# A four-layer graph network: the ring is cleared beside the table's reload, SyncE stores the ranks, and the first attention layer takes its tiles in another order

## The chip, the cores and the metric

The program runs on one core of a Trainium2 chip. The metric is the device time of one execution in microseconds (us). The kernel before took 1046.01 us, the median of three runs (1043.44 to 1046.23).

The engines are called PE (TensorE), DVE (VectorE), ACT (ScalarE), POOL (GpSimd) and SP (SyncE). SP only issues transfers. POOL issues transfers too, and it alone issues the indirect ones, which take their row numbers from a table in SBUF.

## The reference

There are 4096 nodes with 256 features each. The adjacency matrix is symmetric, has its diagonal set, and holds on average about five neighbours per node. Each layer is added to its input and the sum is normalized:

```
x = layernorm(x + relu(concat(x@Ws+bs, (adj@x/deg)@Wn+bn) @ Wc + bc))   # layer 0: mean over the neighbours
x = layernorm(x + hard_attention(x, adj))    # layer 1: 8 heads, each takes its best neighbour's value / 8
x = layernorm(x + softmax_attention(x, adj) @ Wo + bo)                   # layer 2
x = layernorm(x + relu(x@w_self.T + (adj@x[:,0])[:,None] * w_neigh.sum(1)))   # layer 3
```

Only neighbours take part in the attention of layers 1 and 2, so only a few rows of keys and values are needed for each node.

## The kernel before, in words

Everything goes by tiles of 128 nodes, T = 32 of them. The phases follow each other in time like this.

**Layer 0 (0 to about 420 us).** PE multiplies the dense adjacency matrix (fp8, kept in SBUF as `adj8`, 32 tiles) with the projected features (line 495), one node tile per pass of a loop over `a`. Beside it PE and DVE extract a list of each node's neighbours. At pass `LISTED` = 26 the lists are complete; `classes` and `ranks` (DVE) then rank all nodes by degree, largest first. SP (`a_sync`) loads each tile's own inputs (`load_own`, line 351) and stores each tile's result row and its keys and values (`store`, lines 356 and 357). The stored rows form the array `rows1`: two rows of 528 floats per node, of which the last 16 floats of the first row hold the node's rank.

**The table (line 310 to 325).** POOL waits for the ranks, stores them into that side column with one transfer (L310), scatters the 32 tiles of neighbour lists into a table sorted by rank with 32 indirect transfers (L314), reloads the sorted table into SBUF with one transfer (L318), and waits for both the ranks' transfer and the reload (`tab_in` 32). Then `clear` waits for the last product of layer 0 and zeroes with two memsets the space in which gathered rows will land: six tiles of `adj8` (L323, 6144 floats per partition) and half of the region that held layer 0's features (L324, 4096 floats). DVE zeroes the other half at its end of layer 0 (L805). The space must be zero because a missing neighbour's gather writes nothing. POOL then waits for DVE's memset (`cleared` 2) and for all of SP's stores (`st_out`).

**Layer 1 (`first_layer`).** Nodes now go by rank, so that tile t needs `CAPS[t]` neighbour rows per node: 15, 8, 8, 7, 7, 6, 6, 6, five times 5, six times 4, seven times 3, four times 2, two times 1. For each tile POOL issues one gather of the nodes' own rows (and own keys) and `CAPS[t]` gathers of neighbour rows, all on line 1136: 175 in all. They land in a ring of 27 rows and a spare ring in the cleared `adj8`; `placed2` decides where, and gives for each tile the last earlier tile whose sum must be finished (`summed`) before its space is overwritten. POOL also stays at most four tiles ahead of DVE's first product (`multiplied`, `LANES` = 4).

For each tile, PE turns the own rows (L1246) and projects the query (`ask`, L1252); DVE multiplies keys by the query (`product`, L1334), reduces (L1377), finds each head's maximum, and multiplies the values by the 0/1 choice (L1396, "picked"); PE sums the picked rows (`total`, L1224 and L1226); DVE takes the moments (L1339, L1343) and, for tiles in pairs, the inverse root with ACT's square root (L1282) and Newton's step (L1357 to L1365); ACT normalizes into `x2b` (L1289); SP stores it (L1193). A later stage turns the result (`turn`, L1234), projects it for layer 2 (`project`, L1240), and SP stores that too (L1196). PE's order in pass t is: turn_own(t+1), project(t-4), ask(t+1), total(t), turn(t-3). ACT's: own_turned(t+1), then in odd passes root and normalize of tiles t-3 and t-2, then query2(t-4), turned(t-3).

**Layer 2 (`second_layer`).** POOL first waits until all 32 tiles of x2 are stored, then issues 143 gathers of x2 rows (L1136 again, "s_region<-x"), 32 scatters of the results (L1455) and six mask loads.

**Layer 3** starts when all engines have met after layer 2 (line 1637), and is the last 104 us.

Of the kernel before, what the change touches and what calls it, by code (L numbers as in the profile page):

```python
# [96 lines left out]
SPARE1 = SPARED * N // 4  # L97
PLACE1 = placed2([(c + 2) * ROW for c in CAPS], RING1, SPARE1)
PLACE2 = placed([c + 1 for c in CAPS], RING2)
# [33 lines left out]
def build_program(nc, dram, out):  # L133

    with ExitStack() as ctx:
# [150 lines left out]
        def a_gpsimd(pool):  # L286
            def load(t):
                if t >= 4:
                    pool.wait_ge(adj_in[t % 4], 16 * (t // 4))
                    pool.wait_ge(s["words_done"], t - 3)  # L290
                if t == XT0:
                    pool.wait_ge(s["z_done"], PAIRS)
                pool.dma_start(adj8[:, t, :, :].rearrange("p c i -> p (c i)"), dram["adj_tiles"][t]).then_inc(adj_in[t % 4], 16)  # L293

            pool.wait_ge(s["xs_in2"], 16)
            load(0)
            pool.wait_ge(s["xs_in3"], 16)
            for t in range(1, 4):
                load(t)
            for z in range(1, PAIRS, 2):  # L300
                pool.wait_ge(s["z_rest"], z + 1)
                pool.tensor_scalar(xp[:, 2 * z:2 * z + 2, D:2 * D], zr[z % 4].rearrange("p (c d) -> p c d", d=D), LOW, None,
                                   ALU.mult).then_inc(s["low_odd"], 1)
            for t in range(4, T):
                load(t)


            pool.wait_ge(s["ranked"], 2)
            side = rows1.rearrange("(t p two) w -> p t two w", p=P, two=2)[:, :, 0:1, 2 * D:ROW]
            pool.dma_start(side.rearrange("p t a o -> p t (a o)"), listf[:, :, :]).then_inc(s["tab_in"], 16)  # L310

        def make_table(pool):
# [5 lines left out]
            pool.dma_start(tabw[:, 0:T, :], table.rearrange("(t p) n -> p t n", p=P)).then_inc(s["tab_in"], 16)  # L318
            pool.wait_ge(s["tab_in"], 32)

        def clear(pool):
            pool.wait_ge(s["agg_done"], T)
            pool.memset(adj8[:, T - SPARED:T, :, :].rearrange("p t c i -> p (t c i)").bitcast(F32), 0.0)  # L323
            pool.memset(carve(CLEAR, CLEAR), 0.0).then_inc(s["cleared"], 1)  # L324
            pool.wait_ge(s["cleared"], 2)
            for u in range(2):
                pool.wait_ge(st_out[u], 32 * (T // 2))

        def a_sync(sp):
# [23 lines left out]
            def store(t):  # L353
# [3 lines left out]
                sp.dma_start(rows(kv1, t)[:, 0:2 * D], row1[t % 2][:, D:3 * D]).then_inc(st_out[t % 2], 16)  # L357

            load_own(0)
            load_own(1)  # L360
# [5 lines left out]
            sp.dma_start(wq1, dram["WQ1T"].rearrange("(k p) n -> p k n", p=P)).then_inc(s["w1_in"], 16)  # L366
            for a in range(T + 2):
                if 1 <= a < T - 1:
                    load_own(a + 1)
                if a >= 2:  # L370
                    store(a - 2)
# [202 lines left out]
        def a_vector(dve):  # L574
# [229 lines left out]
            post(T - 1)  # L804
            dve.memset(carve(0, CLEAR), 0.0).then_inc(s["cleared"], 1)  # L805

# [343 lines left out]
        def first_layer():  # L1150
# [26 lines left out]
            def block_of(t):  # L1177
                at, n = PLACE1[t][0], (CAPS[t] + 1) * ROW
                return ring_at(at + n, D), ring_at(at, n).rearrange("p (s n) -> p s n", n=ROW)
# [7 lines left out]
            def sync(sp):  # L1187
                sp.wait_ge(s["kv_done"], T)
                load_pair(sp, S, "WQ2", "WK2")
                for t in range(T + 2):  # L1190
                    if t < T:
                        sp.wait_ge(S["x_ready"], t + 1)
                        sp.dma_start(x2[t * P:(t + 1) * P, :], x2b[t % XB]).then_inc(S[X_OUT[t % XB]], 16)  # L1193
                    if t >= 2:
                        sp.wait_ge(S["q2_ready"], t - 1)
                        sp.dma_start(q2[(t - 2) * P:(t - 1) * P, :], qo[(t - 2) % QB]).then_inc(S["q_out%d" % ((t - 2) % QB)], 16)  # L1196
                for k in range(XB):
# [4 lines left out]
            def gpsimd(pool):  # L1202
                for t in range(T):
# [6 lines left out]
                    pool.sem_inc(paced, 1)  # L1210
                    gather(pool, ring_at(at + CAPS[t] * ROW, WHOLE), own1, tabw[:, t, 2 * SLOTS:2 * SLOTS + 1], N - 1, lane(S, "own_in", t), False)
                    for k in range(CAPS[t]):
                        gather(pool, block[:, k, :], rows1, tabw[:, t, k:k + 1], 2 * N - 1, lane(S, "kv_in", t), True)

            def tensor(pe):
                multiply_pair(pe, S, 2)

                def total(t):
# [5 lines left out]
                    pe.matmul(bank, ident, x, start=True, stop=False)  # L1224
                    for k in range(CAPS[t] + 1):
                        mm = pe.matmul(bank, ident, block[:, k, D:2 * D], start=False, stop=(k == CAPS[t]))  # L1226
                    mm.then_inc(S["summed"], 1)
# [29 lines left out]
                for t in range(T + 4):  # L1257
                    if t + 1 < T:
                        assert PLACE1[t + 1][1] is None or PLACE1[t + 1][1] < t
                        turn_own(t + 1)  # L1260
                    if t >= 4:
                        project(t - 4)
                    if t + 1 < T:
                        ask(t + 1)
                    if t < T:
                        total(t)
                    if 3 <= t < T + 3:
                        turn(t - 3)

            def scalar(act):  # L1270
# [46 lines left out]
            def vector(dve):  # L1317
                front, back = Steps(dve, S["front"], 0, paced), Steps(dve, S["back"], 0, paced)
                dve.wait_ge(s["tab_in"], 32)
                front(dve.tensor_scalar(negb[:, :, 0:SLOTS - 1], tabf[:, :, SLOTS + 1:2 * SLOTS], beb[:, 0:1], None, ALU.add))  # L1320
# [7 lines left out]
                def product(t):  # L1328
                    n = CAPS[t] + 1
                    keys = block_of(t)[1][:, :, 0:D]  # L1330
                    q = asked(t).rearrange("p (o n) -> p o n", o=1).to_broadcast([P, n, D])
                    dve.wait_ge(lane(S, "kv_in", t), landed(t, lambda v: CAPS[v]))
                    dve.wait_ge(S["queried"], t + 1)
# [33 lines left out]
                def body(t):  # L1367
                    tail, paired = t >= 2, t >= 3 and t % 2
                    n = CAPS[t] + 1
                    block = block_of(t)[1]  # L1370
# [9 lines left out]
                    front.wait()  # L1380
                    front(dve.tensor_tensor(lg3, lg3, negb[:, t, 0:n].rearrange("p (s o) -> p s o", o=1).to_broadcast([P, n, H]), ALU.add))
                    if paired:
# [3 lines left out]
                    if paired:  # L1386
# [3 lines left out]

                    front(dve.scalar_tensor_tensor(out=tabw[:, t, 0:n - 1], in0=tabf[:, t, SLOTS + 1:SLOTS + n], scalar=-1.0e-24,
                                             in1=block[:, 0:n - 1, 2 * D:2 * D + 1].rearrange("p s o -> p (s o)"),
# [244 lines left out]
        with nc.Block() as block:  # L1637
            @block.gpsimd
            def _(pool):
# [6 lines left out]
                with pool.Else():  # L1646
                    pool.sem_inc(u3["mask_in"], 16 * SPARED)
                    pool.wait_ge(s["tab_in"], 16)
                    meet(pool, 1)
# [350 lines left out]
```

## Time and profile before

| | us |
|---|---|
| median of three runs | 1046.01 |
| the profiled execution | 1049.03 |
| its span, first to last instruction | 1047.2 |
| POOL busy | 435.6 |
| PE busy | 801.8 |
| DVE busy | 692.3 |
| ACT busy | 338.7 |
| first gather of layer 1 starts | 431.49 |
| first gather of layer 2 starts | 688.55 |

Busy times are sums over the whole span. POOL's rows are issue times: the transfer itself runs on the DMA engines and lands some microseconds later. In the views, a bracket behind a row gives how long the engine sat idle before it and what ended that; "issue" there means that nothing the profile shows was waited for. The profiled execution has 1.8 us outside its span.

### The profile page before, as it was taken

Reading aid. Unit: us, or ns where it says so; the run is one execution under the profiler, and the core shown is the slowest. Engines: PE = TensorE matmul, PEld = TensorE weight load, DVE = VectorE, ACT = ScalarE, POOL = GpSimd, SP = SyncE. Lnnn points to the kernel's source line nnn. Section 1 sums busy time; section 2 is a strip of 40 time slices with the busy share of each in tenths; the row PEclk is TensorE's granted clock in tenths of the full one; section 3 lists DMA queues with packets and bytes.
Section 4 is the critical chain, followed back from the end, with each engine's and each line's share of the span. In section 5 each row is a group of like instructions: output and inputs, shape, how many; then the busy total and the mean of one; then the engine's idle time right before and its main releaser. Section 6 shows DMA issues by size and latency. Waiting matters only on the chain. (4 is left out here: it accounts for less than half of the span.)

```text
span 1047.2 us, 14762 instructions
## 1 busy us (share of the span) xinstructions
PE 801.8 (77%) x4416; PEld 530.0 (51%) x4416; DVE 692.3 (66%) x2178; ACT 338.7 (32%) x938; POOL 435.6 (42%) x436
## 2 busy tenths in 40 slices
PE   6979999999999997227787889845666677643884
PEld 5735555555555453116665667624444445432763
DVE  4687778888888833367888899804654556741475
ACT  0513333234332343000112223324443444421375
POOL 1400000000000066777777777257777777730000
PEclk9989999999999998559899999967888988986987
DMA  8666787867873132556888989543479644415012
GB/s 282 68 71 114 120 136 119 135 129 126 128 128 87 62 114 90 152 168 197 243 267 270 279 296 299 171 144 115 120 140 178 162 133 151 137 50 183 1 66 95
DMA packets 77950, 155.15 MB, mean 148 GB/s; under 512 B 13041, under 2 KB 41715, under 8 KB 77872
## 3 DMA queue, kind: packets, MB, share of 16 engines
q0 software_dynamic: 31200, 95.35, 43.8%
q1 hardware_dynamic: 46672, 58.87, 16.3%
q8 instruction: 35, 0.57, 0.2%
q14 instruction: 43, 0.35, 0.1%
HBM read 184.28 MB, written 34.77 MB: 209 GB/s over the span
## 5 line engine op out<-in xcount | busy, mean ns | idle before, releaser
L495 PE MATMUL ps<-s_region,s_adj 128*128 128x512 f16 x1024 | 244.2, 382 | 0.0
L1136 POOL DMA_INDIRECT s_region<-x,s_region x143 | 150.2, 1050 | 69.4 <-issue 42.4
L495 PEld LDWEIGHTS ps<-s_region,s_adj 128*128 128x128 fp8e4 x1024 | 98.4, 98 | 115.3 <-issue 20.4
L1490 PE MATMUL ps<-s_region,s_cf 128*128 128x256 f32 x350 | 104.0, 457 | 63.5 <-ACT s_region L1522 63.5
L1136 POOL DMA_INDIRECT s_region<-rows,s_region x133 | 133.6, 1004 | 43.4 <-issue 40.3
L1548 DVE CUSTOM_DVE_ANT_0 ps<-s_region 128x256 f32<-128x256 f32 x175 | 69.0, 457 | 104.3 <-DMA s_region<-x,s_region 103.9
L293 POOL DMA_DIRECT2D s_adj<-in_adj_tiles x32 | 17.4, 543 | 263.2 <-PE ps L422 233.5
L1490 PEld LDWEIGHTS ps<-s_region,s_cf 128*128 128x128 f32 x350 | 75.9, 228 | 90.3 <-ACT s_region L1522 62.7
L1522 ACT ACTIVATE s_region<-s_region 128x256 f32<-128x256 f32 x175 | 73.3, 496 | 1.0
L1226 PE MATMUL ps<-s_region,s_cf 128*128 128x256 f32 x266 | 68.6, 412 | 0.0
L1334 DVE TENSOR_TENSOR s_region<-s_region,ps 128x1280 f32<-128x1280 f32 (+8 forms) x24 | 39.1, 1631 | 39.0 <-DMA s_region<-rows,s_region 36.8
L1226 PEld LDWEIGHTS ps<-s_region,s_cf 128*128 128x128 f32 x266 | 55.9, 210 | 9.3
L536 ACT ACTIVATE s_stat<-s_stat 128x1 f32<-128x1 f32 x32 | 6.5, 203 | 151.6 <-DVE s_stat L739 151.6
L1759 PE MATMUL ps<-s_weights,s_region 128*128 128x256 f32 x128 | 40.7, 447 | 11.2 <-ACT s_region L1806 10.6
L1502 PE MATMUL ps<-s_weights,s_region 128*128 128x256 f32 x128 | 36.5, 408 | 15.1 <-ACT s_region L1526 15.1
L1136 POOL DMA_INDIRECT s_adj<-rows,s_region x42 | 42.2, 1004 | 12.8 <-issue 12.5
L526 ACT ACTIVATE s_region<-ps,s_rdeg 128x256 f32<-128x256 f32 x32 | 15.2, 474 | 76.8 <-issue 62.5
L1396 DVE TENSOR_TENSOR s_region<-s_region,ps 128x1280 f32<-128x1280 f32 (+8 forms) x24 | 39.2, 1632 | 0.8
L1455 POOL DMA_INDIRECT yst<-s_region x32 | 32.9, 1028 | 15.8 <-issue 7.9
L1377 DVE TENSOR_REDUCE s_region<-s_region 128x40 f32<-128x1280 f32 (+8 forms) x24 | 38.7, 1614 | 0.1
L1296 ACT ACTIVATE s_comb<-ps 128x256 f32<-128x256 f32 x32 | 12.3, 384 | 78.6 <-PE ps L1234 74.2
L1224 PE MATMUL ps<-s_region,s_cf 128*128 128x256 f32 x48 | 17.1, 439 | 26.8 <-DVE s_region L1396 26.7
(243 smaller groups left out, 1588.3 us busy)
## 6 DMA issues: line engine op xcount, KB each, us to landing
s_adj<-in_adj_tiles POOLq DMA_DIRECT2D x38, 512.0 KB, 8.7
rows<-s_region SPq DMA_DIRECT2D x32, 264.0 KB, 2.5
s_region<-in_xx SPq DMA_DIRECT2D x32, 256.0 KB, 5.5
rows<-s_region SPq DMA_DIRECT2D x32, 256.0 KB, 3.2
s_region<-yst SPq DMA_DIRECT2D x4, 1032.0 KB, 9.2
s_adj<-in_xT SPq DMA_DIRECT2D x4, 1024.0 KB, 9.2
x<-s_comb SPq DMA_DIRECT2D x32, 128.0 KB, 4.2
q<-s_weights SPq DMA_DIRECT2D x32, 128.0 KB, 4.5
```

The lines of the kernel that those rows point to most:

```text
L495: mm = pe.matmul(BANK_A[a % 2], adj8[:, a, c, :], xp[:, c, :], start=(c == 0), stop=(c == T - 1))
L1136: pool.indirect_dma_start(out=out_ap, out_offset=None, in_=src, in_offset=bass.IndirectOffsetOnAxis(ap=idx, axis=0), bounds_check=last, oo ...
L1226: mm = pe.matmul(bank, ident, block[:, k, D:2 * D], start=False, stop=(k == CAPS[t]))
L1334: dve.tensor_tensor(keys, keys, q, ALU.mult).then_inc(S["multiplied"], 1)
L1377: front(dve.tensor_reduce(lg3, block[:, :, 0:D].rearrange("p s (h n) -> p s h n", n=HD), AX.X, ALU.add))
L1396: dve.tensor_tensor(values, values, pk3.rearrange("p s (h o) -> p s h o", o=1).to_broadcast([P, n, H, HD]), ALU.mult).then_inc(S["picked"], 1)
L1455: pool.indirect_dma_start(out=yst, out_offset=bass.IndirectOffsetOnAxis(ap=tabw[:, t, 2 * SLOTS:2 * SLOTS + 1], axis=0), in_=y2[t % YB], i ...
L1490: mm = pe.matmul(bank, ident, block[:, k, :], start=(k == 0), stop=(k == CAPS[t]))
L1502: mm = pe.matmul(ps[:, 2, 0:D], turnt[:, k * P:(k + 1) * P], both2[k], start=(k == 0), stop=(k == KD - 1))
L1522: act.activation(block[:, k, :], block[:, k, :], ACT.Copy, scale=p[:, k:k + 1]).then_inc(S["weighed"], 1)
L1548: ins = dve.tensor_tensor_reduce(spare, block[:, k, :], qb[t % LANES], 1.0, 0.0, ALU.mult, ALU.add, lg[t % 2][:, k:k + 1])
L1759: mm = pe.matmul(bank, x3T[v][:, k * P:(k + 1) * P], w3s[:, k, :], start=(k == 0), stop=(k == KD - 1))
```

## The change

- The ranks' transfer leaves POOL. SP issues it (`side_ranks`) in pass `LISTED + 3` = 29 of its layer-0 loop, ahead of `load_own(30)`, on a semaphore of its own (`side_out`).
- POOL no longer waits for the table's reload before it clears. It issues the reload, zeroes its six tiles of `adj8`, and only then waits for the reload and for `side_out`. Its second memset is gone; DVE's memset covers both halves (8192 floats per partition in place of 4096).
- Layer 1 takes the tiles in `ORDER1`: 0, 1, 2, 26, 3, 27, 4, 28, 5, 29, 6, 30, 7, 31, 8 to 25. In neighbour rows: 15, 8, 8, 2, 7, 2, 7, 2, 6, 2, 6, 1, 6, 1, then 5 x5, 4 x6, 3 x7. The ring's placement is computed for this order. Layer 2's order stays.
- At the end of layer 1, PE does `project` of pass 31 after `total(31)`, and ACT does the last pair's root and normalization in pass 32 ahead of its other work there, where it was in pass 33.

```diff
-PLACE1 = placed2([(c + 2) * ROW for c in CAPS], RING1, SPARE1)
+ORDER1 = [0, 1, 2, 26, 3, 27, 4, 28, 5, 29, 6, 30, 7, 31] + list(range(8, 26))
+CAPS1 = [CAPS[o] for o in ORDER1]
+PLACE1 = placed2([(c + 2) * ROW for c in CAPS1], RING1, SPARE1)
...
             pool.wait_ge(s["ranked"], 2)
-            side = rows1.rearrange("(t p two) w -> p t two w", p=P, two=2)[:, :, 0:1, 2 * D:ROW]
-            pool.dma_start(side.rearrange("p t a o -> p t (a o)"), listf[:, :, :]).then_inc(s["tab_in"], 16)
...
             pool.dma_start(tabw[:, 0:T, :], table.rearrange("(t p) n -> p t n", p=P)).then_inc(s["tab_in"], 16)
-            pool.wait_ge(s["tab_in"], 32)
...
-            pool.memset(adj8[:, T - SPARED:T, :, :].rearrange("p t c i -> p (t c i)").bitcast(F32), 0.0)
-            pool.memset(carve(CLEAR, CLEAR), 0.0).then_inc(s["cleared"], 1)
+            pool.memset(adj8[:, T - SPARED:T, :, :].rearrange("p t c i -> p (t c i)").bitcast(F32), 0.0).then_inc(s["cleared"], 1)
+            pool.wait_ge(s["tab_in"], 16)
+            pool.wait_ge(s["side_out"], 16)
...
+            def side_ranks():
+                sp.wait_ge(s["ranked"], 2)
+                side = rows1.rearrange("(t p two) w -> p t two w", p=P, two=2)[:, :, 0:1, 2 * D:ROW]
+                sp.dma_start(side.rearrange("p t a o -> p t (a o)"), listf[:, :, :]).then_inc(s["side_out"], 16)
...
             for a in range(T + 2):
+                if a == LISTED + 3:
+                    side_ranks()
...
-            dve.memset(carve(0, CLEAR), 0.0).then_inc(s["cleared"], 1)
+            dve.memset(carve(0, 2 * CLEAR), 0.0).then_inc(s["cleared"], 1)
...
-                    gather(pool, ring_at(at + CAPS[t] * ROW, WHOLE), own1, tabw[:, t, 2 * SLOTS:2 * SLOTS + 1], N - 1, lane(S, "own_in", t), False)
-                    for k in range(CAPS[t]):
-                        gather(pool, block[:, k, :], rows1, tabw[:, t, k:k + 1], 2 * N - 1, lane(S, "kv_in", t), True)
+                    gather(pool, ring_at(at + CAPS1[t] * ROW, WHOLE), own1, tabw[:, ORDER1[t], 2 * SLOTS:2 * SLOTS + 1], N - 1, lane(S, "own_in", t), False)
+                    for k in range(CAPS1[t]):
+                        gather(pool, block[:, k, :], rows1, tabw[:, ORDER1[t], k:k + 1], 2 * N - 1, lane(S, "kv_in", t), True)
...
-                    if t >= 4:
+                    if 4 <= t != T - 1:
                         project(t - 4)
...
                         total(t)
+                    if t == T - 1:
+                        project(t - 4)
...
-                    if t % 2 and 3 <= t <= T + 1:
-                        root(t - 3)
-                        normalize(t - 3)
-                        normalize(t - 2)
+                    if t % 2 and 3 <= t < T or t == T:
+                        last = t - 2 if t == T else t - 3
+                        root(last)
+                        normalize(last)
+                        normalize(last + 1)
```

## Rows read from the trace of the kernel before

**Rows 1.** POOL's waits: engine, line, waited for, total us, times, longest.
```profile
POOL s_region L1136 <- DMA x<-s_comb: 26.2, 1, 26.2
```

**Rows 2.** POOL's timeline, 366 to 432: start, duration, engine, line, operation [idle before].
```profile
369.60 1.72 POOL L310 DMA_DIRECT2D rows<-s_listf  x1 [58.12 <-DVEq L781]
371.63 1.05 POOL L314 DMA_INDIRECT table<-s_region,s_rank  x1 [0.31 <-issue]
...
414.53 1.76 POOL L318 DMA_DIRECT2D s_region<-table  x1 [2.25 <-issue]
421.54 5.22 POOL L323 MEMSET s_adj<- 128x6144 f32 x1 [5.25 <-DMA s_region<-table]
...
431.49 1.10 POOL L1136 DMA_INDIRECT s_region<-rows,s_region  x1 [1.02 <-issue]
```

**Rows 3.** DVE's timeline, 411 to 425.
```profile
411.95 3.47 DVE L805 MEMSET s_region<- 128x4096 f32 x1 [0.80 <-issue]
421.52 5.50 DVE L1320 TENSOR_SCALAR s_listf<-s_region,s_beb 128x480 f32<-128x480 f32 x1 [6.09 <-DMA s_region<-table]
```

**Rows 4.** SP's timeline, 372 to 426.
```profile
377.98 0.34 SPq L351 DMA_DIRECT2D s_region<-in_xx  x1
...
420.16 0.43 SPq L357 DMA_DIRECT2D rows<-s_region  x1
```

**Rows 5.** SP's waits.
```profile
SPq L1617 <- DMA rows<-s_region: 2.3, 1, 2.3
```

**Rows 6.** POOL's timeline, 478 to 662: gathers of layer 1.
```profile
478.17 1.02 POOL L1136 DMA_INDIRECT s_region<-rows,s_region  x1 [2.46 <-PE ps L1226]
...
640.42 1.00 POOL L1136 DMA_INDIRECT s_adj<-rows,s_region  x1 [0.30 <-issue]
...
661.40 1.00 POOL L1136 DMA_INDIRECT s_region<-rows,s_region  x1 [0.30 <-issue]
```

**Rows 7.** Stages of layer 1: busy us (instructions) of each engine, granted clock, DMA share, GB/s.
```profile
478.00:560.00 82.00, 63.97 (x254) 50.37 (x255) 68.17 (x109) 13.05 (x35) 62.94 (x63) 0.90 0.80 246
620.00:662.00 42.00, 39.45 (x186) 31.52 (x184) 39.95 (x105) 13.75 (x39) 32.26 (x33) 1.00 0.93 305
```

**Rows 8.** DVE's timeline in layer 1: products (L1334) and picks (L1396).
```profile
500.29 2.29 DVE L1334 TENSOR_TENSOR s_region<-s_region,ps 128x2048 f32<-128x2048 f32 x1 [0.22 <-DMA s_region<-rows,s_region]
...
506.04 2.29 DVE L1396 TENSOR_TENSOR s_region<-s_region,ps 128x2048 f32<-128x2048 f32 x1
...
646.04 1.22 DVE L1334 TENSOR_TENSOR s_adj<-s_adj,ps 128x1024 f32<-128x1024 f32 x1
...
649.64 1.22 DVE L1396 TENSOR_TENSOR s_adj<-s_adj,ps 128x1024 f32<-128x1024 f32 x1
...
651.64 0.95 DVE L1334 TENSOR_TENSOR s_region<-s_region,ps 128x768 f32<-128x768 f32 x1
...
674.54 0.69 DVE L1334 TENSOR_TENSOR s_region<-s_region,ps 128x512 f32<-128x512 f32 x1 [1.51 <-PE ps L1252]
```

**Rows 9.** PE's timeline in layer 1: query projections (L1252) and sums (L1224, L1226).
```profile
458.14 2.07 PE L1252 MATMUL ps<-s_weights 128*128 128x256 f32 x4 [0.47 <-ACT s_weights L1278]
...
508.38 0.70 PE L1224 MATMUL ps<-s_region,s_cf 128*128 128x256 f32 x2 [0.91 <-DVE s_region L1396]
...
514.43 1.03 PE L1252 MATMUL ps<-s_weights 128*128 128x256 f32 x4
...
651.05 0.59 PE L1224 MATMUL ps<-s_adj,s_cf 128*128 128x256 f32 x2
651.48 1.89 PE L1226 MATMUL ps<-s_adj,s_cf 128*128 128x256 f32 x8
```

**Rows 10.** Timeline of ACT, SP and POOL at the end of layer 1.
```profile
683.21 0.20 ACT L1282 ACTIVATE s_region<-s_region 128x2 f32<-128x2 f32 x1
...
684.42 1.02 ACT L1289 ACTIVATE s_comb<-ps,s_region 128x256 f32<-128x256 f32 x2 [1.02 <-DVE s_region L1365]
...
...
685.85 0.45 SPq L1193 DMA_DIRECT2D x<-s_comb  x1
```

More of the change, by code:

```diff
@@ L1177, in block_of @@
             def block_of(t):
-                at, n = PLACE1[t][0], (CAPS[t] + 1) * ROW
+                at, n = PLACE1[t][0], (CAPS1[t] + 1) * ROW
                 return ring_at(at + n, D), ring_at(at, n).rearrange("p (s n) -> p s n", n=ROW)
@@ L1192, in sync @@
                         sp.wait_ge(S["x_ready"], t + 1)
-                        sp.dma_start(x2[t * P:(t + 1) * P, :], x2b[t % XB]).then_inc(S[X_OUT[t % XB]], 16)
+                        sp.dma_start(rows(x2, ORDER1[t]), x2b[t % XB]).then_inc(S[X_OUT[t % XB]], 16)
                     if t >= 2:
                         sp.wait_ge(S["q2_ready"], t - 1)
-                        sp.dma_start(q2[(t - 2) * P:(t - 1) * P, :], qo[(t - 2) % QB]).then_inc(S["q_out%d" % ((t - 2) % QB)], 16)
+                        sp.dma_start(rows(q2, ORDER1[t - 2]), qo[(t - 2) % QB]).then_inc(S["q_out%d" % ((t - 2) % QB)], 16)
                 for k in range(XB):
@@ L1224, in total @@
                     pe.matmul(bank, ident, x, start=True, stop=False)
-                    for k in range(CAPS[t] + 1):
-                        mm = pe.matmul(bank, ident, block[:, k, D:2 * D], start=False, stop=(k == CAPS[t]))
+                    for k in range(CAPS1[t] + 1):
+                        mm = pe.matmul(bank, ident, block[:, k, D:2 * D], start=False, stop=(k == CAPS1[t]))
                     mm.then_inc(S["summed"], 1)
@@ L1318, in vector @@
                 front, back = Steps(dve, S["front"], 0, paced), Steps(dve, S["back"], 0, paced)
-                dve.wait_ge(s["tab_in"], 32)
+                dve.wait_ge(s["tab_in"], 16)
+                dve.wait_ge(s["side_out"], 16)
                 front(dve.tensor_scalar(negb[:, :, 0:SLOTS - 1], tabf[:, :, SLOTS + 1:2 * SLOTS], beb[:, 0:1], None, ALU.add))
@@ L1328, in product @@
                 def product(t):
-                    n = CAPS[t] + 1
+                    n = CAPS1[t] + 1
                     keys = block_of(t)[1][:, :, 0:D]
                     q = asked(t).rearrange("p (o n) -> p o n", o=1).to_broadcast([P, n, D])
-                    dve.wait_ge(lane(S, "kv_in", t), landed(t, lambda v: CAPS[v]))
+                    dve.wait_ge(lane(S, "kv_in", t), landed(t, lambda v: CAPS1[v]))
                     dve.wait_ge(S["queried"], t + 1)
@@ L1368, in body @@
                     tail, paired = t >= 2, t >= 3 and t % 2
-                    n = CAPS[t] + 1
+                    n = CAPS1[t] + 1
                     block = block_of(t)[1]
@@ L1380, in body @@
                     front.wait()
-                    front(dve.tensor_tensor(lg3, lg3, negb[:, t, 0:n].rearrange("p (s o) -> p s o", o=1).to_broadcast([P, n, H]), ALU.add))
+                    front(dve.tensor_tensor(lg3, lg3, negb[:, ORDER1[t], 0:n].rearrange("p (s o) -> p s o", o=1).to_broadcast([P, n, H]), ALU.add))
                     if paired:
@@ L1389, in body @@
                     front(dve.tensor_tensor(pk3, lg3, l_max.rearrange("p (o h) -> p o h", o=1).to_broadcast([P, n, H]), ALU.is_equal))
-                    front(dve.scalar_tensor_tensor(out=tabw[:, t, 0:n - 1], in0=tabf[:, t, SLOTS + 1:SLOTS + n], scalar=-1.0e-24,
+                    front(dve.scalar_tensor_tensor(out=tabw[:, ORDER1[t], 0:n - 1], in0=tabf[:, ORDER1[t], SLOTS + 1:SLOTS + n], scalar=-1.0e-24,
                                              in1=block[:, 0:n - 1, 2 * D:2 * D + 1].rearrange("p s o -> p (s o)"),
@@ L1647, in _ @@
                     pool.sem_inc(u3["mask_in"], 16 * SPARED)
-                    pool.wait_ge(s["tab_in"], 16)
+                    pool.wait_ge(s["side_out"], 16)
                     meet(pool, 1)
```

## The prediction

> **What bounds the kernel now.** I read the engines' waits first, because busy shares average over four layers. POOL's waits in layers 1 and 2 hold one long one: 26.2 us ahead of layer 2's first gather, for the stores of x2 [rows 1]. Otherwise POOL issues layer 1's gathers without a pause: from 478.17 to 661.40 there are 141, so 140 steps, 183.23 / 140 = 1.31 us each [rows 6]. Only one other wait is there, 2.46 us ahead of the fourth tile, for PE's sum of the first, whose ring space it takes [rows 6]. PE and DVE are well filled (64 and 68 of 82 us, later 39 and 40 of 42) [rows 7], but up to the last dozen tiles they wait for rows to land. So the end is set by POOL's chain: ranks, scatters, reload, clearing, 175 gathers, the tail of layer 1, then layer 2's gathers. Whatever shortens a link of it moves the end one for one, and I look at two links: 369.6 to 431.49, and 662.4 to 688.55.
>
> The sums are made in the profiled execution (1049.03 us: span 1047.2 and 1.8 outside). It is 3.0 above the median of 1046.01; I subtract the same gain from either.
>
> **The front, POOL's part.** The ranks' transfer held POOL from 369.60 to 371.63 [rows 2]: minus 2.03 us. All 32 scatters and their completion move up by that, so the reload is issued at 414.53 - 2.03 = 412.50 and POOL is free again 1.76 later, at 414.26. The `adj8` memset (5.22) then ends at 419.5. The reload landed 7.0 us after its start (421.54 - 414.53 [rows 2]), so now at 419.5 as well. The second memset is gone from POOL. These edits alone would put the clear's end at 419.5 in place of 430.47, which is 431.49 less the 1.02 us of idle time before it [rows 2].
>
> **The front, DVE's part.** Its memset doubles: 411.95 + 2 x 3.47 = 418.9 [rows 3]. It comes after DVE's last work for layer 0, and DVE's next (L1320) needs the reload anyway. The Trainium skill, "VectorE: DVE Perf Modes", section on zero memsets, says that a memset takes one cycle per element whatever the type; by its 0.96 GHz the memset would end at an estimated 420.5. The row (0.85 ns per element) is what I use, and either end lies ahead of the next step.
>
> **The front, what is late next.** POOL also waits for SP's last stores. They depend on PE, DVE and ACT finishing tile 31 of layer 0, not on POOL: issued at 420.16 for 0.43, then 2.3 us until landed [rows 4, 5], so 422.9. This wait was hidden before (POOL cleared until 430.47) and becomes the binding one. From the clear's end to the first gather took 1.02 us [rows 2]; I keep that. First gather at 422.9 + 1.0 = 423.9 in place of 431.49: **minus 7.6 us**. If it were not for the stores, 419.5 + 1.0 would give 11.0; that is the far end. The near end is a clash of the two memsets (first rival).
>
> **The ranks on SP.** SP gets there after the stores at about 376.3, long after the ranks (369.6), and issues one transfer in many 64-byte pieces. Queued behind it is `load_own(30)` at 377.98 [rows 4]. Its data is read a whole pass of PE (about 10 us) later, so even the 6.6 us that this transfer took to land from POOL's queue hides; its own use is at 420. At zero cost, or at worst the full 6.6 us less the pass's cover, still zero.
>
> **The first layer's gathers.** Their number is the same, 175, and so is POOL's pitch. Does the order add waits? Running `placed2` by hand for the new sizes: tile 3 needs the sum of tile 0, as before (the 2.46 us stay); tile 8 needs that of tile 4; 10 of 5, 12 of 6, 14 of 8, 18 of 14. What limits the sums is a chain through PE: from picked(t) PE does total(t), turn, turn_own, project and ask(t+2), and only then can product(t+2) start. At 7 neighbours this took 508.38 to 515.46 less 0.54 of waiting for a DMA, 6.5 us [rows 9]. The DVE part from product to picked is 500.29 to 508.33, 8.0, with 8 rows (7 neighbours and the own one), and 646.04 to 650.86, 4.8, with 4 [rows 8]: so 0.8 us per row and 1.6 fixed, and 0.8 more in every second tile for Newton's step (650.86 to 651.64). With large tiles all along the two overlap. With a small tile between (3 rows, 4.0 + 0.8), DVE has only 4.8 us of work in those 6.5 and waits: a pair large + small takes 6.5 + 8.0 = 14.5 where POOL needs 11 x 1.31 = 14.4; at 6+2, 13.4 against 13.1; at 6+1 (twice), 13.4 against 11.8. The lag grows by some 4 us over the pairs. Following it tile by tile, in times of the kernel before, sum 4 is done at 508.4 and POOL wants tile 8 at 510.8; sum 14 is done at 576 and POOL wants tile 18 at 578.8. Both hold, by 2 us. Then come 5 and 4 neighbours, by the same formula 6.8 and 6.0 us of DVE (Newton's half counted) against 7.8 and 6.5 of POOL, and the lag is gone before the last seven tiles. So I take no new wait on POOL: zero, with 0 to 4 us as bounds.
>
> **The tail.** Before, the last six tiles were the smallest. POOL needed 3 and 2 gathers, 3.9 and 2.6 us, for each, DVE by the formula 4.4 and 3.6, so it fell behind: the last product started 674.54 - 661.40 = 13.1 us after the last gather [rows 6, 8]. With 3 neighbours POOL and DVE both need 5.2, and DVE was 5.6 behind at the last such tile (640.42 to 646.04 [rows 6, 8]); I take 5.9. The last product then starts at 667.3: minus 7.2. After it the work is longer, since the tile is larger. Product to picked 4.8 (646.04 to 650.86 [rows 8]), sum 2.3 (651.05 to 653.37 [rows 9]): 674.4. Then, by PE's and ACT's new order, project(27), query2(27), turn(28) and turned(28) follow one another, of which I count 1.0 (like the query projection [rows 9]), 0.5, 0.4 and 0.5, because ACT has query2(27) and turned(28) ahead of the root: 676.8. DVE's moments are ready before that (675.6). Root to normalization 1.2, as 683.21 to 684.42 [rows 10]: 678.0. Before SP stores the last x2 it stores query2(28), which ACT makes only after the two normalizations: 1.0 [rows 10] + 0.4, then 0.5 of issue: 679.9. From the last store's issue to layer 2's first gather 2.7 us passed (685.85 [rows 10] to 688.55, which is 662.40 and the wait of rows 1): 682.6 in place of 688.55. **Minus 6.0 us**; bounds 4 (lag of 7.5) and 7.5 (lag of 5).
>
> **Layer 2 and after.** Its own weights and rows are loaded by SP after the last q2 store. They come some 8 us after the first gather in place of 6.3, and the first score needs 15 gathers to land, some 20 us: covered.
>
> **Sum.** 7.6 + 6.0 = 13.6. 1049.03 - 13.6 = 1035.4 for an execution like the profiled one; 1046.01 - 13.6 = **1032.4 us** against the median. All times below are on the median's scale.
>
> **Rivals.**
> 1. *The two memsets exclude each other.* For it: DVE's L1320, 480 elements, took 5.50 us exactly while POOL's 5.22 us memset ran [rows 2, 3]. So one engine can hold the other off for a whole instruction. Against it: DVE's memset did not stretch POOL's issue of the reload, 1.76 beside 1.72 for L310 [rows 2]. If it holds, POOL's memset waits for DVE's to 418.9, ends at 424.1, first gather 425.1: gain 6.4 + 6.0, 1033.6 us. The Trainium skill, "SBUF — State Buffer", section on the two sides of SBUF, has an exclusive lock for whichever starts first, but says elsewhere on the page that an instruction of VectorE with at most one SBUF input outside the two-port modes does not contend. By that rule nothing is lost here; the L1320 row agrees with the first half, and no row of this trace shows two memsets together.
> 2. *The alternation costs POOL a few microseconds.* The two margins of 2 us above are small, and one slower landing uses them up. Price: 3 to 4 us: 1036 us.
> 3. *The alternation costs more than everything gained: slower.* The place is the five large-small pairs, the mechanism PE's chain between picks, the price its clock. The query projection took 2.07 us at the lower level (1.2 GHz) and 1.03 at the upper (2.4 GHz) [rows 9]. At the lower level PE's 6.1 us of that chain double, a pair takes 20.7 us instead of 14.4, and POOL stalls 6.3 per pair. Three pairs at that level, less the 2 us of margin, cost 17 and give 1049 us; all five give about 1063. It decides from two to three pairs on. For it: new idle time in PE right after a stretch at a low clock. Against it: this stretch had a granted clock of 0.90 [rows 7], and PE's work in it is no less.
> 4. *Only the front is gained*, since the new last tiles land late (the DMA engines were 0.93 busy at the end [rows 7]): 1046.01 - 7.6 = 1038.4.
>
> **How the numbers follow.** Forecast 0.62, rival 1 0.10, rival 2 0.15, rival 3 0.05, rival 4 0.05, something unseen 0.03. The forecast's own bounds run from the best tail (minus 1.5) and scatter of the median itself (about 2 us) to 1034.5. The range reaches from 1028.5 to 1038, which takes in rivals 1 and 2 and most of 4's neighbourhood. What a measurement of this kernel tells from no change is about 0.3%, 3.1 us. All but rivals 3 and the unseen are faster by more: faster 0.92, same 0.03, slower 0.05.
>
> **What would show it.** Right: the first gather of layer 1 at about 424 with a wait for SP's stores (or no visible releaser) before it; POOL's memset of 5.2 beside DVE's of 6.9; one gap of about 2.5 us at the fourth tile and no other in layer 1; the wait ahead of layer 2's first gather 20 us in place of 26.2; 251 to 252 us later the end of POOL's layer 2, unchanged. Wrong: POOL's memset of 9 us or starting at 419 (rival 1); gaps ahead of gathers released by PE's sums near tiles 8 or 18 (rival 2); a granted clock well under 0.9 between 470 and 550 (rival 3); a wait of 26 us left (rival 4). If the stores had landed well before 422.9, the front would gain more than I say.

## The result and the profile after

The changed kernel took 1040.65 us, the median of 9 runs (1038.64 to 1042.42); its runs stand to those of the kernel before as 0.9945 [0.993, 0.9961]. That is 5.4 us of the 1046.01, where 13.6 were forecast: 1040.65 lies outside the range that ended at 1038. A second set gave 0.9976 [0.9958, 0.9995]: a gain of 2.5 us, and anything from 0.5 to 4.4. The two intervals overlap only at their edges.

The profiled execution took 1038.64 us (span 1036.9), the fastest of its nine, while the profiled one of before (1049.03) lay 3.0 above its median. Their difference of 10.4 us flatters the change, and I use the two traces for places, not for the total.

POOL's timeline after, from the reload to the first gather (line numbers past 360 have moved by 9 or so; L1145 was L1136):
```profile
413.12 1.76 POOL L320 DMA_DIRECT2D s_region<-table  x1 [1.47 <-DMA table<-s_region,s_rank]
414.87 5.24 POOL L324 MEMSET s_adj<- 128x6144 f32 x1
423.24 1.09 POOL L1145 DMA_INDIRECT s_region<-rows,s_region  x1 [3.13 <-issue]
```
These answer to [rows 2]. The `adj8` memset follows the reload at once, the second memset is gone, and the first gather starts at 423.24 in place of 431.49. POOL now sits idle for 3.13 us ahead of it. DVE's timeline beside it:
```profile
412.48 6.88 DVE L814 MEMSET s_region<- 128x8192 f32 x1 [1.65 <-issue]
419.90 0.47 DVE L1333 TENSOR_SCALAR s_listf<-s_region,s_beb 128x480 f32<-128x480 f32 x1 [0.54 <-DMA s_region<-table]
```
The two memsets ran side by side from 414.87 to 419.36 at full length (6.88 us for twice the 3.47, and 5.24 beside 5.22 [rows 2, 3]): rival 1 is out. The Trainium skill, "SBUF — State Buffer", section "Who interferes with whom", had said so for VectorE instructions with at most one SBUF input and outside the two-port modes, and here the trace agrees for a memset, which has no input. SP's timeline, from the ranks' transfer on:
```profile
376.06 0.46 SPq L364 DMA_DIRECT2D rows<-s_listf  x1
377.66 2.10 SPq L353 DMA_DIRECT2D s_region<-in_xx  x1
...
419.83 0.43 SPq L359 DMA_DIRECT2D rows<-s_region  x1
```
and SP's waits (total, times, longest):
```profile
SPq L1630 <- DMA rows<-s_region: 1.9, 1, 1.9
```
The last store was issued at 419.83 + 0.43 and landed 1.9 later, at 422.2. The first gather came 1.1 after that: the wait named in the prediction as the new binding one. POOL's row does not name it ("issue"), but in all ten traces with the new front the first gather starts 3.40 to 3.42 us after the start of that last store's issue, while in the two traces of the kernel before it was 11.33 and 11.18.

POOL's timeline in layer 1 and behind it:
```profile
470.09 1.01 POOL L1145 DMA_INDIRECT s_region<-rows,s_region  x1 [2.73 <-PE ps L1235]
...
503.11 1.01 POOL L1145 DMA_INDIRECT s_region<-rows,s_region  x1 [0.67 <-issue]
...
574.50 1.02 POOL L1145 DMA_INDIRECT s_region<-rows,s_region  x1 [3.81 <-PE ps L1235]
575.83 0.99 POOL L1145 DMA_INDIRECT s_region<-rows,s_region  x1 [0.30 <-issue]
577.94 1.00 POOL L1145 DMA_INDIRECT s_region<-rows,s_region  x1 [1.12 <-issue]
...
657.62 1.00 POOL L1145 DMA_INDIRECT s_adj<-rows,s_region  x1 [0.30 <-issue]
678.97 0.99 POOL L1145 DMA_INDIRECT s_region<-x,s_region  x1 [20.34 <-DMA x<-s_comb]
```
The first wait answers to the one in [rows 6], the last to [rows 1]. New are 3.81 us at tile 18, ended by a sum of PE, 1.12 just behind, and 0.67 at 503. By the marks of POOL's chain, the two profiled executions compare like this (us; the tail is POOL's wait ahead of layer 2's first gather):

| | first gather | layer 1, first to last gather | tail | layer 2's first gather |
|---|---|---|---|---|
| before | 431.49 | 229.91 | 26.15 | 688.55 |
| after | 423.24 | 234.38 | 20.34 | 678.97 |
| forecast change | -7.6 | 0 | -6.0 | -13.6 |
| measured change | -8.25 | +4.47 | -5.81 | -9.58 |

Front and tail came as forecast; the middle did not.

What PE did there, its timeline from 491 to 514. The trace has two records for each of these fp32 matmuls, and a sum is called here by the records of its second row: the "sum of 16" below is x16, behind the x2 of the nodes' own rows.
```profile
491.51 1.03 PE L1261 MATMUL ps<-s_weights 128*128 128x256 f32 x4
496.32 0.70 PE L1233 MATMUL ps<-s_region,s_cf 128*128 128x256 f32 x2 [3.79 <-DVE s_region L1409]
496.86 5.30 PE L1235 MATMUL ps<-s_region,s_cf 128*128 128x256 f32 x16
...
513.04 1.22 PE L1233 MATMUL ps<-s_region,s_cf 128*128 128x256 f32 x2 [3.78 <-DVE s_region L1409]
514.06 5.68 PE L1235 MATMUL ps<-s_region,s_cf 128*128 128x256 f32 x16
```
and the windows of these stretches (the column after POOL is the granted clock, 1.00 for 2.4 GHz):
```profile
486.00:496.00 10.00, 5.81 (x28) 4.35 (x26) 8.53 (x14) 2.54 (x7) 7.78 (x8) 1.00 0.89 279
496.00:502.00 6.00, 5.67 (x18) 4.66 (x19) 4.06 (x12) 0.00 (x0) 4.57 (x5) 0.72 0.65 180
513.00:519.50 6.50, 6.46 (x18) 5.30 (x19) 3.73 (x11) 0.00 (x0) 4.98 (x6) 0.60 0.76 236
```
After its query projection PE has nothing to do until DVE's pick, 3.8 us later, and the sum of 16 then takes 5.3 to 5.7 us. The mean clocks of 0.72 and 0.60 mix the two levels. In windows of half a microsecond the granted clock is still 1.00 when the first of the two sums begins, 0.50 (1.2 GHz) from 498.0 to 501.0, inside the sum, and 1.00 again from 501.5; around the second it is 0.50 from 511.5 to 518.0. DVE's next product stands behind it:
```profile
504.96 2.29 DVE L1347 TENSOR_TENSOR s_region<-s_region,ps 128x2048 f32<-128x2048 f32 x1 [0.81 <-PE ps L1261]
```
Not rows on their way ended its wait, but the query projection, which PE issues behind the sum. This explanation is tested below. That the kernel before already had the slow kind is in PE's timeline of before, in rows that the prediction did not show:
```profile
499.19 1.22 PE L1224 MATMUL ps<-s_region,s_cf 128*128 128x256 f32 x2 [2.99 <-DVE s_region L1396]
500.20 4.58 PE L1226 MATMUL ps<-s_region,s_cf 128*128 128x256 f32 x16
...
508.92 3.62 PE L1226 MATMUL ps<-s_region,s_cf 128*128 128x256 f32 x16
...
535.53 0.70 PE L1224 MATMUL ps<-s_region,s_cf 128*128 128x256 f32 x2 [1.97 <-DVE s_region L1396]
536.07 4.87 PE L1226 MATMUL ps<-s_region,s_cf 128*128 128x256 f32 x14
```
4.58 us after 2.99 of idleness, where the sum that I had taken from [rows 9], 3.62 us long, stood behind 0.91; and a sum of 14 took 4.87 after 1.97, against 3.19 for the fast kind. But there a slow sum held up nothing, for DVE's products waited for rows to land (DVE's timeline of before):
```profile
536.79 1.75 DVE L1334 TENSOR_TENSOR s_region<-s_region,ps 128x1536 f32<-128x1536 f32 x1 [0.46 <-DMA s_region<-rows,s_region]
...
545.77 1.75 DVE L1334 TENSOR_TENSOR s_region<-s_region,ps 128x1536 f32<-128x1536 f32 x1 [2.61 <-DMA s_region<-rows,s_region]
```
So the slow sums are not new with this change. New is that DVE's large products wait for PE.

### The profile page after: what moved, and what is told of

It reads as the page before. It is cut to its first block and busy times, and to the rows that moved or that the text cites. A ratio compares the mean times of both kernels' runs of the same rounds, so it can differ in the third digit from the quotient of the medians.

```text
span 1036.9 us, 14763 instructions
## 1 busy us (share of the span) xinstructions
PE 801.8 (77%) x4416; PEld 530.2 (51%) x4416; DVE 688.7 (66%) x2178; ACT 336.5 (32%) x938; POOL 428.1 (41%) x434
## 5 line engine op out<-in xcount | busy, mean ns | idle before, releaser
L1145 POOL DMA_INDIRECT s_region<-x,s_region x143 | 148.7, 1040 | 63.7 <-issue 42.7
L1145 POOL DMA_INDIRECT s_region<-rows,s_region x134 | 134.2, 1001 | 50.8 <-issue 43.3
L316 POOL DMA_INDIRECT table<-s_region,s_rank x32 | 31.4, 981 | 69.1 <-issue 69.1
L1347 DVE TENSOR_TENSOR s_region<-s_region,ps 128x1024 f32<-128x1024 f32 (+8 forms) x23 | 39.2, 1706 | 27.7 <-DMA s_region<-rows,s_region 23.4
L1145 POOL DMA_INDIRECT s_adj<-rows,s_region x41 | 41.0, 1001 | 12.5 <-issue 11.9
L1409 DVE TENSOR_TENSOR s_region<-s_region,ps 128x1024 f32<-128x1024 f32 (+8 forms) x23 | 39.3, 1708 | 0.8
```

The lines of the kernel that those rows point to most:

```text
L316: pool.indirect_dma_start(out=table, out_offset=bass.IndirectOffsetOnAxis(ap=rank[:, t:t + 1], axis=0), in_=tabw[:, t, :], in_offset=None) ...
L1145: pool.indirect_dma_start(out=out_ap, out_offset=None, in_=src, in_offset=bass.IndirectOffsetOnAxis(ap=idx, axis=0), bounds_check=last, oo ...
L1347: dve.tensor_tensor(keys, keys, q, ALU.mult).then_inc(S["multiplied"], 1)
L1409: dve.tensor_tensor(values, values, pk3.rearrange("p s (h o) -> p s h o", o=1).to_broadcast([P, n, H, HD]), ALU.mult).then_inc(S["picked"], 1)
```

## The experiments

Theory C is: the alternation leaves PE idle ahead of each large sum, its clock falls, the sum ends late, and the query projection and next product with it, until POOL waits for sum 14. Its rivals, as each set of expectations words them, leave out the clock, or put the loss elsewhere.

**The two halves and both again.** First, the change split in two, each half on the kernel before.

`front_only`: the ranks on SP and the new clearing, with the old order and the old end (cut; here and below the edit is given against the changed kernel).
```diff
-ORDER1 = [0, 1, 2, 26, 3, 27, 4, 28, 5, 29, 6, 30, 7, 31] + list(range(8, 26))
-CAPS1 = [CAPS[o] for o in ORDER1]
-PLACE1 = placed2([(c + 2) * ROW for c in CAPS1], RING1, SPARE1)
+PLACE1 = placed2([(c + 2) * ROW for c in CAPS], RING1, SPARE1)
```


> Only the front of the change: ranks stored by SP, one memset on POOL beside the reload, DVE's memset doubled; tile order as before. Theory A (each part moves POOL's chain one for one, and the rest of the program passes it on): first gather near 423.5, front gain 7.6 to 8.3, ratio about 0.9925 (1038 where before is 1046). Theory B (the front's gain is partly taken back downstream, or the earlier first gather meets something slower): first gather still near 423.5, but the ratio is 0.995 or more. By the profiled pair alone (8.25 us earlier) nothing tells the two apart.

Measured: 1036.53 us (6 runs), ratio 0.9921 [0.9894, 0.9949], which is 8.3 us (5.3 to 11.1). First gather 419.62, layer 1's issue (first to last gather) 229.37, tail 26.18. The front alone is worth more than the whole change was in the same rounds (`after_again` below).

`order_only`: the reverse, the new order and new end with the old front (cut).
```diff
+            side = rows1.rearrange("(t p two) w -> p t two w", p=P, two=2)[:, :, 0:1, 2 * D:ROW]
+            pool.dma_start(side.rearrange("p t a o -> p t (a o)"), listf[:, :, :]).then_inc(s["tab_in"], 16)
...
-            dve.memset(carve(0, 2 * CLEAR), 0.0).then_inc(s["cleared"], 1)
+            dve.memset(carve(0, CLEAR), 0.0).then_inc(s["cleared"], 1)
```


> Only the new tile order with its placement and the end's reordering of PE and ACT; the front as before. Theory A: tail minus 5.8 to 6.0, less 3.5 us of new gaps in POOL's issue at tiles 16 and 18 as in the profile of the changed kernel: net minus 2.3, ratio 0.998. Theory C (the alternation costs more in a typical execution than in the profiled one, since PE's clock level varies): ratio 1.000 to 1.005, with gaps released by PE's sums of 4 us and more. The prediction's own sum would be minus 6, ratio 0.994.

Measured: 1046.74 us (12 runs), ratio 1.0016 [0.9996, 1.0037]: nothing gained. Against the two traces of the kernel before (tail 26.2 and 25.7, issue 229.91 and 229.55) the tail of 20.72 is 5.0 to 5.4 shorter, and layer 1's issue of 237.35 is 7.4 to 7.8 longer, with this wait at tile 18:
```profile
584.20 1.01 POOL L1140 DMA_INDIRECT s_region<-rows,s_region  x1 [6.65 <-PE ps L1230]
```
So the order pays for its tail in the middle, and within the interval all of the change's net gain is the front's.

`after_again` and `before_again`: both kernels unchanged, on the same chip.

> The changed kernel once more, for a second profile and for the sum of the parts on the same chip. If the parts add, its ratio is the product of the two others. Theory A: 0.9905 (minus 10). Theory C: 0.994 to 0.995 as measured before, and the second profile has larger gaps than 3.8 and 1.1 us in POOL's issue at the middle of layer 1.

> The kernel before once more, for a second profile. The first profiled execution was 1049.0, 3 us over the median of 1046.0. If that surplus sits in one stage, this profile (near 1046 by chance) shows it there: layer 2's stretch of 246.5 us or the end of 112 us is then about 3 us shorter, while the front and layer 1 keep 431.5 and 230.9.

Measured: 1041.97 us (12 runs), ratio 0.9976 [0.9958, 0.9995], and 1042.89 us in the one run of before. The product of the two halves' ratios is 0.9937, below this interval, but the interval of that product reaches into it. In the trace of `after_again` layer 1's issue took 239.23, since four of its six large sums were slow and not two: PE's timeline, first and last of the four,
```profile
494.38 1.22 PE L1233 MATMUL ps<-s_region,s_cf 128*128 128x256 f32 x2 [3.79 <-DVE s_region L1409]
495.39 5.70 PE L1235 MATMUL ps<-s_region,s_cf 128*128 128x256 f32 x16
...
571.12 1.10 PE L1233 MATMUL ps<-s_region,s_cf 128*128 128x256 f32 x2 [2.55 <-DVE s_region L1409]
572.01 4.09 PE L1235 MATMUL ps<-s_region,s_cf 128*128 128x256 f32 x12
```
and POOL waited 6.67 us at tile 18. Which sums are hit varies from execution to execution. The first scatter came at 368.47 here and at 370.81 in `after`; over the traces with the new front it moves by 3.7 us, so that only differences behind layer 0 are compared.

**Is it the clock?** `warm` keeps PE busy with work whose result nobody reads, 20 identity matmuls ahead of each of the six large sums.
```diff
+                    if t in (4, 6, 8, 10, 12, 14):
+                        for _ in range(20):
+                            pe.matmul(ps[:, 1, D:D + P], ident, ident, start=True, stop=True)
                     if t < T:
                         total(t)
```


> The changed kernel with 20 products of the identity by itself (128 columns, into an unused half of a bank; about 0.11 us each, 2.2 us) put on PE ahead of the sums of tiles 4, 6, 8, 10, 12 and 14, inside waits of 2.5 to 3.8 us. Theory C (the alternation leaves PE idle just ahead of each large sum, its clock is then granted at the lower level for part of that sum, the picks fall behind, and POOL waits at tiles 8, 16, 17 and 18): the sums of 16 and 14 products take 3.6 and 3.2 us instead of 5.3 to 5.7, product 14 starts 4 us or more sooner, POOL's gaps after the first shrink from 8 to at most 1.5 us, ratio 0.991 (minus 9) beside 0.9976 and 0.9945 of the changed kernel. Theory D (the chain of PE and DVE is too long at any clock, and the clock is a detail): gaps of 4 us or more stay, ratio 0.995 or more.

Measured: 1038.15 us (6 runs), ratio 0.9938 [0.9918, 0.9958]. The clock was held, 1.00 from 486 to 580, and all six sums ran at full speed. Yet POOL waited 5.72 us at tile 18, between the 3.81 and 6.67 of the changed kernel. PE's timeline tells why:
```profile
520.78 4.63 PE L1276 MATMUL ps<-s_cf 128*128 128x128 f32 x40
525.25 0.60 PE L1233 MATMUL ps<-s_region,s_cf 128*128 128x256 f32 x2
525.68 3.19 PE L1235 MATMUL ps<-s_region,s_cf 128*128 128x256 f32 x14
```
The 20 dummies took 4.63 us, twice the 2.2 that I had expected. DVE's pick for this sum (521.82, 2.02 long) was ready at 523.84, so that the row of 14 could have started some 0.6 later as in `warm_fit` below, at 524.4; it had to wait for the dummies: 1.3 us lost here, 0.4 to 1.6 at the other five by the same reckoning. This run could not tell the theories apart; it had replaced one delay by another.

`warm_fit` repeats it with few enough dummies that they end before the pick (edit against `warm`).
```diff
-                        for _ in range(20):
+                        for _ in range({4: 14, 6: 14, 8: 10, 10: 10, 12: 12, 14: 8}[t]):
```


> The changed kernel plus dummy matmuls (identity by identity, 8 to 14 at a time, about 0.23 us each) on PE ahead of the sums of tiles 4, 6, 8, 10, 12 and 14, now few enough to end before DVE's pick arrives: 14, 14, 10, 10, 12, 8 of them, 3.2, 3.2, 2.3, 2.3, 2.8, 1.9 us where PE idled 3.8, 3.8, 3.0, 3.0, 3.4, 2.6. Theory C (chain through PE at full clock is itself about as long as POOL's pace, and the lower clock adds its part on top): granted clock 1.00 from 486 to 560, all six sums at 3.6 / 3.2 / 2.8 us, sum 14 about 144 us after the first gather (147.6 and 151.1 in the two runs of the changed kernel, 149.4 with the overlong dummies), POOL's wait at tile 18 down from 3.8 and 6.7 to 0.5 to 1.5 us, first-layer issue 230.5 to 231.5, tail 20: median about 1036, ratio 0.991 to 0.993. Theory D (the clock plays no part in what POOL waits for): the wait at tile 18 stays at 4 us or more and the ratio is 0.995 or higher.

Measured: ratio 0.9874 [0.9834, 0.9914], median 1035.13 us (4 runs, and 1045.35 for the kernel before in these rounds, so that the two medians stand as 0.9902). PE's timeline, sums of tiles 4, 6 and 14:
```profile
495.52 0.70 PE L1233 MATMUL ps<-s_region,s_cf 128*128 128x256 f32 x2 [0.66 <-DVE s_region L1412]
496.06 3.62 PE L1235 MATMUL ps<-s_region,s_cf 128*128 128x256 f32 x16
...
511.10 3.62 PE L1235 MATMUL ps<-s_region,s_cf 128*128 128x256 f32 x16
...
565.78 2.75 PE L1235 MATMUL ps<-s_region,s_cf 128*128 128x256 f32 x12
```
its windows,
```profile
486.00:503.00 17.00, 15.63 (x86) 13.61 (x87) 13.91 (x31) 4.34 (x13) 13.01 (x13) 1.00 0.82 254
503.00:520.00 17.00, 15.57 (x89) 13.30 (x88) 14.44 (x28) 3.70 (x11) 12.99 (x13) 1.00 0.88 271
```
and all that is left of POOL's wait at tile 18:
```profile
572.91 0.99 POOL L1145 DMA_INDIRECT s_region<-rows,s_region  x1 [0.77 <-issue]
```
Layer 1's issue took 230.25, 4.1 less than in `after`. The chain from sum 4 to sum 14 took 565.78 - 496.06 = 69.7 us, against 73.9 (570.81 - 496.86) in `after` and 76.6 in `after_again`: the slow sums' 4.2 and 6.9 us. Nothing but the filling of idle time was added, and the wait went: with this order, the clock is what makes POOL wait. The chain was timed in one trace with the fitting dummies. Part of the gain was given back at the end, where the last sum in this execution was itself slow (x8 in 3.58 us, 1.89 in `after`) and the tail 22.04, 1.7 longer.

**Other orders.** They change only the list `ORDER1`; in neighbour rows per tile each is given behind its name.

`smalls_mid` (15 8 8 7 7 6 6 6, then 2 2 2 2 1 1, then 5 x5, 4 x6, 3 x7):
```diff
-ORDER1 = [0, 1, 2, 26, 3, 27, 4, 28, 5, 29, 6, 30, 7, 31] + list(range(8, 26))
+ORDER1 = list(range(8)) + list(range(26, 32)) + list(range(8, 26))
```


> The changed kernel with the six small tiles in one row after the eight largest: 15, 8, 8, 7, 7, 6, 6, 6, then 2 2 2 2 1 1, then 5 x5, 4 x6, 3 x7. No large and small tile alternate, so large sums lie beside the next tile's products as before the change. Theory C: no gap released by a sum in the middle; one wait of 1 to 3 us where POOL runs four small tiles ahead; the tail as short as in the changed kernel (20.5), ratio 0.988 to 0.990 (minus 11 to 12). Theory E (any order that ends with 3 neighbours costs as much in the middle as it saves at the end): ratio 0.992 or more, like the front alone.

Measured: 1034.37 us (6 runs), ratio 0.9902 [0.9884, 0.992]. Layer 1's issue 232.26, tail 18.82. The small tiles in a row cost POOL two waits of 1.39 and 2.18 us. Slow sums are in this trace too, one of 16 in 4.61 us and two of 14 in 4.87 and 4.84, and no wait of POOL follows from them: that sums are slow is not enough, they must lie on the chain as in the alternation.

`end_only` (the order of before, with the new end and the new front):
```diff
+ORDER1 = list(range(T))
```


> The changed kernel with the old order of tiles (the smallest last), but the new order of PE's and ACT's work at the end of layer 1. It splits the 5.4 us by which the tail is shorter. By the rows, the square root of the last pair waited from 680.4 to 683.2 behind other work on ACT, so the reordering alone should give up to 2.8 us here: tail 23.5 to 24.5 instead of 26.2, the rest of L1 unchanged (229.5), ratio 0.990. If the reordering does nothing, the tail is 26.2 and the ratio that of the front alone, 0.992.

Measured: 1034.55 us (6 runs), ratio 0.9902 [0.9881, 0.9923]; issue 230.02, tail 24.52. The reordered end is worth 1.7 us of tail (26.18 in `front_only`; 1.2 against the second trace of before), so of the tail's gain some 4 us are the order's.

`searched` (an irregular order, found with a recurrence of POOL, DVE and PE built from the durations of the traces):
```diff
+ORDER1 = [0, 1, 2, 9, 21, 19, 31, 12, 30, 26, 29, 14, 25, 28, 8, 7, 3, 27, 20, 5, 11, 4, 13, 15, 22, 6, 16, 24, 10, 18, 17, 23]
```


> The changed kernel with an irregular order of tiles (15 8 8 5 3 3 1 5 1 2 2 4 3 2 5 6 7 2 3 6 5 7 4 4 3 6 4 3 5 4 4 3 neighbours), chosen by a recurrence over the rows' durations so that POOL meets no wait and DVE is nearly caught up at the end, because larger tiles leave it time. Expected: L1's issue 229.5 to 231, lag of the last product 4 to 5 us, tail 18.5 to 19.5, ratio 0.987 (minus 13 to 14, the size that was predicted for the change itself). If PE's clock makes any alternation costly, gaps of several us show here too and the ratio is 0.992 or more.

Measured: 1033.31 us (5 runs), ratio 0.989 [0.9873, 0.9908]; issue 230.17, tail 21.77. POOL's issue came as expected; the tail was 2.3 us longer than the upper end of what was expected, which was not followed up.

`searched_again`, the same once more:

> The irregular order once more (unchanged against the earlier run, ratio 0.989 there), to have it on one chip with the other two: first-layer issue 230.2, tail 21.8, ratio 0.987 to 0.991, median 1032 to 1034. If it was luck of one chip, 0.993 or higher.

Measured: ratio 0.9887 [0.9849, 0.9925], median 1035.24 us (4 runs); issue 229.67, tail 21.71.

`two_large` (two large tiles for each small one):
```diff
+ORDER1 = [0, 1, 2, 3, 26, 4, 5, 27, 6, 7, 28, 8, 9, 29, 10, 11, 30, 12, 13, 31] + list(range(14, 26))
```


> The changed kernel with the order of the first layer's tiles as large, large, small from tile 3 on (small tiles at places 4, 7, 10, 13, 16, 19) in place of large, small. Theory C: with two large tiles one behind the other DVE's 8 us and PE's 6.5 us overlap every second time, so the chain no longer sets the pace: only the wait of 2.5 to 3 us at the fourth tile, no wait near tile 18, first-layer issue 229.5 to 231; the small tiles come later and DVE is a little more behind at the end, tail 20 to 23; median 1034 to 1036, ratio 0.989 to 0.992. Rival (every small tile among large ones costs POOL its wait, by whatever mechanism, and six are still there): waits of 3 to 7 us by PE's sums as before, ratio 0.994 to 0.998.

Measured: 1037.52 us (4 runs), ratio 0.9908 [0.9873, 0.9943]. Its issue was 229.63 with no wait at tile 18, though two of its sums of 16 were slow, 4.74 and 5.07 us (PE's timeline, the second):
```profile
505.53 0.97 PE L1233 MATMUL ps<-s_region,s_cf 128*128 128x256 f32 x2 [3.79 <-DVE s_region L1409]
506.30 5.07 PE L1235 MATMUL ps<-s_region,s_cf 128*128 128x256 f32 x16
```
So here a slow sum costs POOL nothing, with a second large tile that gives DVE 8 us of work beside it. The tail missed my expectation: 25.15, since DVE was still 9.6 us behind at the last tile (product at 660.45, last gather 650.89), and the last sum was slow too.

The lowest ratios are those of `warm_fit`, `searched` (twice), `smalls_mid` and `end_only`, 0.9874 to 0.9902, all below the 0.9945 and 0.9976 of the changed kernel. Their intervals overlap with each other and with that of `front_only`, so it was not settled which is best, nor that any order beats the old one behind the new front.

## Why the prediction was wrong

**The front: right.** The first gather was forecast at 423.9 and came at 423.24. Counted from the last store's issue, the front gained 7.8 to 7.9 us (11.33 and 11.18 before, 3.41 after), and alone it gave 8.3 us (5.3 to 11.1) where 7.6 were forecast. The named wait for SP's last stores was the binding one.

**The ranks on SP: right, at zero.** The transfer of many small pieces held up the issue of the next one, `load_own(30)`, which took 2.10 us in place of 0.34 [rows 4]. The last store still went out at 419.83, so that the 2 us were hidden, as argued.

**The tail: right.** 20.3 to 20.7 us in place of 25.7 to 26.2. The last product lagged the last gather by 6.4 us (664.06 - 657.62), where I took 5.9.

**Layer 2 and after: right.** From layer 2's first gather to the end the two spans differ by 0.7 us.

**The first layer's gathers: wrong, and this is the step that failed.** "So I take no new wait on POOL: zero, with 0 to 4 us as bounds" became 4.5 us in one trace, 9.7 in the next (239.23 - 229.55 of the second trace of before), and 7.4 to 7.8 for the order alone. The hand-made walk through the pairs was nearly sound for a full clock. It had sum 14 done at 576, 144.5 us after the first gather, with 2.8 us to spare before tile 18. With the clock held, sum 14 started 143.5 us after the first gather and was done at 146.2, 1.7 later than in the walk, and 0.77 us of waiting was left. What it lacked was the price of the clock. I had priced PE's chain by one row at the upper level and set the lower level apart as rival 3, all or nothing: 6.3 us a pair, for which "a granted clock of 0.90 [rows 7]" spoke against. In fact it strikes part of the time and part of a pair: 1.3 to 2.3 us on the row of a sum, in two to four sums of six, which made sum 14 start 4.2 and 6.9 us late. With margins of 2 us and a chain that hands every delay on to sum 14, two such sums are enough.

Two readings led me astray. The mean clock of a stretch hides what matters: from 478 to 560 it was 0.90 before and 0.92 after,
```profile
478.00:560.00 82.00, 60.34 (x252) 48.49 (x253) 63.91 (x137) 14.86 (x43) 62.73 (x63) 0.92 0.85 266
```
while the slow parts moved onto the chain. And the trace of before held the slow sum at 499.19, 9 us ahead of the fast one that I used. "PE's work in it is no less" was beside the point: the slow sums were there before as well (4.58, 4.87, 4.87 and 4.44 us from 500 to 557), but rows on their way, not PE, ended DVE's waits behind them. The alternation lengthened the idle time ahead of the large sums (2.6 to 3.8 us, where it was 0 to 3.0) and made DVE's next large product wait for the query projection behind the slow sum.

**The rivals.** Rival 2 named the right place (waits by PE's sums at tiles 8 and 18) and priced it at 3 to 4 us, half of what the order alone cost, and its reason was a slower landing; rival 3 named the right mechanism with a price three times too high (by its own terms all five pairs give 1062 and not 1063). The truth lies between the two, where I had put no case. Rivals 1 and 4 did not happen. Had the order cost nothing, the forecast would have stood within its range: `warm_fit`'s ratio of 0.9874 [0.9834, 0.9914], taken of 1046.01, is 1032.8 us (1028.6 to 1037.0), against 1032.4; by the ratio of its medians, 0.9902, it is 1035.8. Four runs do not tell these apart.

## What to carry to other kernels

When a new order leaves an engine's work between two waits, look through all rows of the group that others wait for, and price it by the slow ones as well as by the fast one; then ask what ends the wait of whoever stands behind it. Here slow sums cost nothing as long as DVE waited for rows to land, and 4 to 7 us once DVE waited for PE. A stage's mean clock says nothing of whether the slow part is on the chain. Split a change of several parts on the chip before keeping it: here one half gave all of the gain and the other took some of it back.

## What the runs showed of the hardware

- Large sums ran slowly, in part at a granted clock of 0.50, after idle stretches of PE of 2.0 to 3.8 us, but not every time, and the length of the last stretch does not tell which. In `after` and `after_again`, 2.95 us were followed by a full-speed sum in four of four cases, 3.4 by one fast and one slow, 2.55 likewise, 3.8 by a slow one in four of four; in both traces of before 2.0 us were followed by a slow sum of 14 (4.87 us). Filling the gap down to 0.7 us went with a clock of 1.00 around all six sums of `warm_fit`.
- POOL's memset of 24 KB per partition and DVE's of 32 KB ran beside each other at full speed. DVE's L1320, 5.50 us beside POOL's memset in both traces of before, took 0.47 as that memset was ending. Why it was held there and DVE's memset was not stays open.
- The transfer of many 64-byte pieces took SP 0.46 us to issue, and the next one behind it took 2.10 in place of 0.34; in all ten traces with the new front that next one took 2.08 to 2.13.
